# Causal attention with the keys on the partitions: scores kept, shifted and exponentiated in SBUF

## The chip, the cores and the metric

The kernel runs on one core of one Trainium2 chip. The metric is the device time of one execution in microseconds; lower is better. Three runs are shown for the kernel before, with a median of 1417.24 us.

## What is computed

Four layers on x of shape (1, 2048, 128), all in float32, each added to x: a causal softmax attention with 16 heads of 64, a mixture of experts, a linear attention and the mixture again. The change touches the first layer alone. Cut to what matters:

```python
x = layernorm(x)                      # (1, 2048, 128)
K, Q, V = (einsum('bpd,ihd->biph', x, W) for W in (W_K, W_Q, W_V))   # i: 16 heads, h: 64
scores = einsum('biph,biqh->biqp', K, Q)
scores = where(tril, scores, -1e10)   # key p <= query q
attn = softmax(scores / sqrt(64), axis=-1)
z = einsum('biph,biqp->biqh', V, attn)
x0 = x0 + einsum('bqf,df->bqd', z.transpose(0, 2, 1, 3).reshape(b, q, -1), W_O)
```

## The kernel before, in words

`attention` (L47 to L500) first takes the layer norm of x, transposes the weights and x, and then loops over 8 pairs of heads; a pair fills the 128 rows of TensorE's array with 2 x 64. For each pair the projections K and Q (L485) go through PSUM; ScalarE rounds them to the high part (L378, L380), VectorE forms what the rounding lost (L314, L317), and SP copies Q's parts to the other half of the partitions (`second_copies`, L211 to L218). A score is then two matmuls, K with Q's high part (L438) and with Q's low part (L441); on the diagonal a third adds the mask (L440). V is projected last (L494).

The queries lie on the partitions. A unit is one head and one tile of 128 queries, 32 units a pair; its keys come in chunks of up to 512, cut at the diagonal. In a ring of 5 PSUM banks the scores wait while VectorE takes each chunk's maximum (L265) and then the row's (L268, or L263 for one chunk); ScalarE takes the exponential out of PSUM with that maximum as its bias and sums as it goes (L358). As the value product needs the keys on the partitions, TensorE transposes the probabilities 128 by 128 (L451), ScalarE copies one head's to SBUF (L365), VectorE the other's (L274), and TensorE multiplies with V (L468). ScalarE takes z out (L369), TensorE multiplies with W_O laid out block by block so that each head has its own output columns (L476), and VectorE adds each head's output to x, scaled by the reciprocal of its sums (L284, L293).

The order is written out by hand in `issue_order`: every engine's program runs through one list of items, and takes its own from it. The transposes and value products of one step are dealt among the scores of later ones (`back_of`, `spread`), and the projections of the next pair among the last ones. SP issues the second copies of the first pair, then `fetch` (weights and scratch of the later layers, L1148 to L1157), then the other pairs' second copies. GpSimd makes the identity and the mask and then does nothing until the later layers. Behind the last pair VectorE takes the statistics of x that the next layer needs (L301, L305).

Two places of the later layers are read below, for prices: in linear attention GpSimd forms an outer product (L968) while VectorE multiplies (L990) and normalizes (L982); in the mixture VectorE copies an expert's weights within SBUF (L757).

Of the kernel before, what the change touches and what calls it, by code (L numbers as in the profile page):

```python
# [14 lines left out]
P = 128  # L15
BANK = 512
# [29 lines left out]

def attention(nc, shp, keep, x_in, w_k, w_q, w_v, w_o, fetch):  # L47
# [4 lines left out]
    RING = 5  # L52
    STEPS = NT // 2
    UNITS = 4 * STEPS
    SLOTS = 8

    def row(u):
        return u // 4 * 2 + u % 4 // 2

    def chunks(u):  # L60
        return row(u) // TPC + 1

    def width(u, c):
        return min(BANK, (row(u) + 1) * P - c * BANK)

    first_chunk = [sum(chunks(b) for b in range(u)) for u in range(UNITS + 1)]
    N_SC = first_chunk[UNITS]
    first_group = [j * (j + 1) // 2 for j in range(STEPS + 1)]
    N_GR = first_group[STEPS]
    N_PJ = 2 * NC  # L70
    N_V = NC


    V_FIRST = N_SC + N_PJ
    V_BANKS = [RING - 2, RING - 1] * (N_V // 2)
    BANKS = [use % RING for use in range(V_FIRST)] + V_BANKS

    def back_of(j):  # L80
        items = []
        for g in range(j + 1):
            items += [("turn", j, 0, g), ("turn", j, 1, g)]
            if g:
                items += [("value", j, g - 1), None]
        return items + [("value", j, j), None, ("leave", j)]

    def spread(items, weights):

        ends = [round(len(items) * sum(weights[:i]) / sum(weights)) for i in range(len(weights) + 1)]  # L90
        return [items[a:b] for a, b in zip(ends, ends[1:])]

    def slot_weights(n, opens):

        w = [1] * n
        return [0] * ((n + 1) // 2) + w[(n + 1) // 2:] if opens and n > 1 else w

    def exp_slot(c, ne):
        return max(c - 1, 0)

    LATE = 4

    def issue_order(projections):
        order, rest = [], []
        for w in range(UNITS + 1):
            ns = chunks(w) if w < UNITS else 0
            ne = chunks(w - 1) if w else 0
            opens = w % 4 == 1 and w > 4
            fill = []
            if opens:  # L110
                j = w // 4 - 1
                lens = [max(chunks(u) if u < UNITS else 0, chunks(u - 1)) for u in range(w, w + 4)]
                items = back_of(j)
                fill = [rest[:2], rest[2:3], rest[3:4], rest[4:]] if len(rest) > 2 else [rest]
                if j < STEPS - 2 and chunks(4 * (j + 2)) == NC:
                    items, rest = items[:-LATE], items[-LATE:]
                else:
                    rest = []
                rest = rest + [("out", j), ("add", j)]
                dealt = spread(items, [v for i, n in enumerate(lens) for v in slot_weights(n, i == 0)])  # L120
            for k in range(max(ns, ne)):
                if k < ns:
                    order.append(("score", w, k))
                if opens and k == 0:
                    order.append(("sums", j))
                order += fill.pop(0) if fill else []
                order += dealt.pop(0) if w > 4 else []
                order += [("exp", w - 1, c) for c in range(ne) if exp_slot(c, ne) == k]
        j = STEPS - 1
        if not projections:  # L130
            order += [("sums", j), ("out", j - 1), ("add", j - 1)] + back_of(j) + [("out", j), ("add", j)]

            return [it for item in order for it in ([item, ("stats", item[1])] if item and item[0] == "add" else [item])]
        order += [("project", 0), ("sums", j), ("project", 1), ("out", j - 1), ("add", j - 1), ("low", 0)]
        for i, items in enumerate(spread(back_of(j), [1] * (N_PJ - 2))):
            order += [("project", i + 2)] + items + [("low", i + 1)]
        values = [("vproject", m) for m in range(N_V)]
        return order + values[:1] + [("low", N_PJ - 1)] + values[1:2] + [("out", j), ("add", j)] + values[2:]

    order, last_order = ([it for it in issue_order(projections) if it] for projections in (True, False))  # L140
    opening = [(step, i) for i in range(N_PJ) for step in ("project", "low")] + [("vproject", m) for m in range(N_V)]

    with ExitStack() as ctx:
# [9 lines left out]
        ps = [ctx.enter_context(nc.psum_tensor(f"at_ps{i}", [P, BANK], F32)) for i in range(8)]  # L153
        ring = ps[:RING]
        turn_ps = ps[RING:RING + 2]
        z_ps = ps[RING + 2][:, 0:2 * P]
        o_ps = [ps[RING + 2][:, 2 * D:4 * D], ps[RING + 2][:, 0:2 * D]]

        stats = sb("stats", [P, NT, 6])
# [1058 lines left out]
```

## Time and profile before

| | |
|---|---|
| median of 3 runs | 1417.24 us (1416.24 to 1417.28) |
| the profiled execution | 1418.09 us |
| its span, first to last instruction | 1416.4 us |
| mean granted TensorE clock | 0.943 of full speed |
| busy in the span | TensorE 88%, VectorE 68%, ScalarE 56%, GpSimd 10% |
| DMA moved | 41.07 MB, mean 29 GB/s |

PE is TensorE's matmuls, PEld its weight loads, DVE VectorE, ACT ScalarE, POOL GpSimd, SPq SyncE's DMA queue. L12 is line 12 of the kernel. In a row of groups, the names are output<-input, then partitions x elements and type, then how often; busy time and the mean time of one; and the idle time of the engine just before them with what ended it. Matmuls overlap one another, so that their mean time is longer than the distance from one to the next. A float32 matmul shows as two instructions.

### The profile page before, as it was taken

To read this page: it belongs to the slowest core of one execution; us is meant where nothing else is said; L and a number is where in the kernel's file an instruction comes from. 1 tells how busy PE (TensorE), PEld (TensorE's weight loads), DVE (VectorE), ACT (ScalarE), POOL (GpSimd) and SP (SyncE) were. 2 spreads that over 40 slices of the span, in tenths; PEclk is the share of its full clock that TensorE was granted. 3 is DMA by queue.
4 is the path that set the end of the run, shared out by engine and by line. 5 is a ranking of instruction groups with operands and counts; after the bars stand their busy time and mean duration, and the time that the engine had idled before them with its cause. 6 is when DMAs were issued, how large, how long until landed. Compare 5 with 4: busy or idle time off the path is not lost. (4 is left out here: it accounts for less than half of the span.)

```text
span 1416.4 us, 22644 instructions
## 1 busy us (share of the span) xinstructions
PE 1241.6 (88%) x7936; PEld 856.4 (60%) x7936; DVE 959.1 (68%) x2284; ACT 793.5 (56%) x2146; POOL 144.2 (10%) x174
## 2 busy tenths in 40 slices
PE   5999999999999999999999999999996294886285
PEld 3666666666667666666666576666664292443285
DVE  5776777677767767776777677667764263998254
ACT  5766566666657666666666666666652162232043
POOL 1000000000000000000000000000000553553433
PEclk9999999999999999999999999999996596997588
DMA  3950200020001002000200020020000121000023
GB/s 102 140 133 1 60 1 1 1 60 1 1 22 39 1 1 60 1 1 1 60 1 1 16 46 1 0 60 1 1 1 1 49 64 47 0 0 0 27 59 95
DMA packets 52677, 41.07 MB, mean 29 GB/s; under 512 B 14177, under 2 KB 41442, under 8 KB 52578
## 3 DMA queue, kind: packets, MB, share of 16 engines
q1 hardware_dynamic: 50018, 34.50, 11.6%
q0 software_dynamic: 2560, 5.26, 1.1%
q8 instruction: 60, 0.98, 0.3%
q14 instruction: 39, 0.32, 0.1%
HBM read 13.49 MB, written 9.48 MB: 16 GB/s over the span
## 5 line engine op out<-in xcount | busy, mean ns | idle before, releaser
L265 DVE TENSOR_REDUCE at_cmax<-at_ps 128x1 f32<-128x512 f32 (+3 forms) x576 | 350.0, 619 | 169.0 <-PE at_ps L441 167.5
L358 ACT ACTIVATE at_prob<-at_ps,at_nmax 128x512 f32<-128x512 f32 (+3 forms) x640 | 391.8, 622 | 56.4 <-DVE at_nmax L268 53.6
L451 PE MATMUL at_ps<-ident,at_prob 128*128 128x128 f32 x2176 | 307.2, 275 | 19.0 <-DVE at_probT L274 9.6
L451 PEld LDWEIGHTS at_ps<-ident,at_prob 128*128 128x128 f32 x2176 | 249.1, 140 | 91.5 <-issue 25.5
L468 PE MATMUL at_ps<-at_probT,at_v 128*64 128x256 f32 (+1 forms) x2304 | 295.0, 379 | 3.9 <-DVE at_probT L274 3.3
L365 ACT ACTIVATE at_probT<-at_ps 128x512 f32<-128x512 f32 (+1 forms) x288 | 165.3, 574 | 228.0 <-PE at_ps L451 226.5
L438 PE MATMUL at_ps<-at_k_st,at_q_parts 128*128 128x512 f32 (+3 forms) x640 | 283.4, 443 | 8.2 <-ACT at_prob L358 7.2
L441 PE MATMUL at_ps<-at_k_st,at_q_parts 128*128 128x512 f32 (+3 forms) x640 | 251.1, 394 | 0.0
L274 DVE COPY at_probT<-at_ps 128x512 f32<-128x512 f32 (+1 forms) x288 | 189.2, 657 | 69.3 <-PE at_ps L451 66.9
L468 PEld LDWEIGHTS at_ps<-at_probT,at_v 128*64 128x64 f32 x2304 | 141.7, 136 | 129.7 <-issue 51.4
L438 PEld LDWEIGHTS at_ps<-at_k_st,at_q_parts 128*128 128x128 f32 x640 | 120.8, 189 | 87.3 <-ACT at_prob L358 50.6
L358 ACT ACTIVATION_READ_ACCUMULATOR at_prob<-at_ps,at_nmax 128x1 f32 x640 | 130.4, 204 | 0.0
L441 PEld LDWEIGHTS at_ps<-at_k_st,at_q_parts 128*128 128x128 f32 x640 | 124.5, 195 | 1.5
L646 POOL IOTA f_xn<- 128x16 uint32 x2 | 0.4, 186 | 1078.2 <-POOLq L504 1069.5
L293 DVE SCALAR_TENSOR_TENSOR x<-at_ps,at_rinv,x 128x128 f32<-128x128 f32 x256 | 77.8, 346 | 21.1 <-PE at_ps L476 18.4
L797 ACT ACTIVATE f_hT<-f_ps,f_wfix 128x128 f32<-128x128 f32 x192 | 54.7, 370 | 35.6 <-PE f_ps L842 35.6
L476 PE MATMUL at_ps<-at_wo_bd,at_zT 128*128 128x256 f32 x256 | 67.1, 384 | 2.0 <-ACT at_zT L369 2.0
L835 PE MATMUL f_ps<-ident,f_xs 128*128 128x128 f32 x48 | 14.3, 299 | 56.7 <-DMA f_xs<-slots_in 56.7
L440 PE MATMUL at_ps<-at_maskb,at_identb 128*128 128x128 bf16 x256 | 58.9, 230 | 0.0
L757 DVE COPY f_wfix<-wall 128x1156 f32 x48 | 37.1, 773 | 27.3 <-issue 26.4
L842 PE MATMUL f_ps<-f_xsT,f_wfix 128*128 128x128 f32 x384 | 55.2, 291 | 0.1
L476 PEld LDWEIGHTS at_ps<-at_wo_bd,at_zT 128*128 128x128 f32 x256 | 46.4, 189 | 13.5 <-ACT at_zT L369 7.9
(184 smaller groups left out, 1254.0 us busy)
## 6 DMA issues: line engine op xcount, KB each, us to landing
at_q_parts<-at_q_parts SPq DMA_DIRECT2D x64, 256.0 KB, 4.3
f_xs<-slots_in SPq DMA_DIRECT2D x48, 64.5 KB, 1.9
slots_in<-zeros SPq DMA_DIRECT2D x2, 1536.0 KB, 19.0
wall<-in_L_ffn_w_dram SPq DMA_DIRECT2D x1, 2048.0 KB, 18.9
wall<-in_L_ffn_w_dram SPq DMA_DIRECT2D x4, 512.0 KB, 6.6
f_got<-slots_out SPq DMA_DIRECT2D x8, 256.0 KB, 3.6
out_dram<-x SPq DMA_DIRECT2D x4, 256.0 KB, 2.4
slots_out<-f_ys,f_back POOLq DMA_INDIRECT x48, 2.2
```

The lines of the kernel that those rows point to most:

```text
L265: dve.tensor_reduce(cmax[:, u % SLOTS, c:c + 1], bank, AX.X, ALU.max).then_inc(s_cmax, 1)
L274: dve.tensor_copy(probT[1][n % 2][:, 0:w], turn_ps[1][:, 0:w]).then_inc(s_probT[1], 1)
L293: last = dve.scalar_tensor_tensor(x[:, 2 * j + i, :], o_ps[i][:, h * D:(h + 1) * D], rinv[:, j % 2, 2 * i + h:2 * i + h + 1], x[:, 2 * j + ...
L358: act.activation(prob[j % 2][u % 4][:, c * BANK:c * BANK + w], ring[k % RING][:, 0:w], ACT.Exp, bias=nmax[:, u % SLOTS:u % SLOTS + 1], acc ...
L365: act.activation(probT[0][n % 2][:, 0:w], turn_ps[0][:, 0:w], ACT.Copy).then_inc(s_probT[0], 1)
L438: pe.matmul(bank[:, 0:w], q_hi[h][:, r * P:(r + 1) * P], keys, start=True, stop=False)
L440: pe.matmul(bank[:, w - P:w], identb[:, :], maskb[:, :], start=False, stop=False)
L441: last = pe.matmul(bank[:, 0:w], q_lo[h][:, r * P:(r + 1) * P], keys, start=False, stop=True)
L451: last = pe.transpose(turn_ps[h][:, b * P:(b + 1) * P], prob[j % 2][2 * i + h][:, t * P:(t + 1) * P], ident[:, :])
L468: last = pe.matmul(z_ps[rows, to:to + w], v[:, t, rows], probT[h][n % 2][:, 2 * P * b:2 * P * b + w], start=t == 0, stop=last_tile)
L476: last = pe.matmul(o_ps[i], zT[j % 2][:, i * P:(i + 1) * P], wo_bd[:, pair, :, :].rearrange("f h d -> f (h d)"), start=True, stop=True)
L842: last = pe.matmul(ps[2 + c % 2][:, f * P:(f + 1) * P], wfix[k][:, f * P:(f + 1) * P], xsT[k][:, :], start=True, stop=True)
```

## The change

The layout is turned: the keys lie on the partitions and 512 queries of both heads side by side in the columns, so that no probability is transposed. As a softmax now runs across partitions, the maximum and the sum can't be taken along the columns. For each chunk g of 512 queries (4 a pair, 32 in all) and each tile t of 128 keys up to the diagonal:

- TensorE writes the scores of both heads to a pair of PSUM banks (a ring of 3 pairs); ScalarE copies them to a store in SBUF of 16896 columns ("keep"), where they stay.
- VectorE takes the elementwise maximum over the tiles ("max"), one instruction a tile, both inputs in SBUF.
- After the last tile TensorE transposes these 128 x 1024 maxima ("turn"), VectorE reduces them ("peak"), TensorE spreads the negative result over all partitions with a matmul ("shift"), and ScalarE copies it to SBUF.
- GpSimd adds the shift to each kept tile in place ("sub"), ScalarE takes the exponential in place ("exp"), VectorE adds the tiles up ("sum"), TensorE multiplies with V ("value").
- TensorE sums the 128 partitions ("total"), VectorE takes the reciprocal of 512 columns and multiplies z by it on the way out of PSUM ("leave"); the output product of both heads is one matmul a query tile, and VectorE adds it to x. Mask and identity are float32r now, and the output weights need no zeros between them.
- Low parts and second copies are made chunk by chunk for K and Q together; `fetch` is issued after the second of them.
- A planner, `attention_plan`, gives each step an engine, a length in us and what it follows, plays this through and writes down each engine's order. The order is fixed then; the waits are on semaphores.

```diff
+    for u, (g, t) in enumerate(units):
+        part = width(g, t) / BANK
+        held = before[u] is not None and units[before[u]]
...
+        step(("max", g, t), "dve", 0.08 + 1.07 * part, ("act", "keep", g, t),
+             g > 1 and ("pe", "turn", g - 2))
+        step(("sub", g, t), "pool", 0.2 + 1.9 * part, ("act", "shift", g))
+        step(("exp", g, t), "act", 0.16 + 0.73 * part, ("pool", "sub", g, t))
+        step(("sum", g, t), "dve", 0.08 + 1.07 * part, ("act", "exp", g, t),
+             g and ("pe", "total", g - 1))
...
+        step(("total", g), "dve", 0.65, ("pe", "total", g))
...
+    urgent = {"pe": ["total", "out", "turn", "shift", "vproject", "same", "project", "score", "value"],
+              "act": ["shift", "vproject", "high", "keep", "exp"],
+              "dve": ["peak", "total", "leave", "add", "low", "max", "sum"], "pool": ["sub"], "sp": ["second"]}
...
+                for n, (_, g) in enumerate(order["sp"]):
+                    sp.wait_ge(s_lo, g + 1)
+                    for h in range(2):
...
+                        sp.dma_start(q[there, :, :].bitcast(F32), q[here, :, :].bitcast(F32)).then_inc(s_second[g % 2], 16)
+                    if n == 1:
+                        fetch(sp)
...
+                for _, g, t in order["pool"]:
+                    if t == 0:
+                        pool.wait_ge(s_shift, g + 1)
+                    rows = scores_of(g, t)
+                    pool.tensor_tensor(rows, rows, shift[g % 2][:, :, skip(g, t):BANK], ALU.add).then_inc(s_sub, 1)
...
+                    if kind == "max":
+                        t = it[2]
+                        full = width(g, 1) == BANK
+                        if t == 0 and full:
+                            continue
...
+                            dve.tensor_tensor(top[:, :, :], scores_of(g, 0), rows, ALU.max).then_inc(s_max, 1 + t)
...
+                        some = top[:, :, skip(g, t):BANK]
+                        dve.tensor_tensor(some, some, rows, ALU.max).then_inc(s_max, 1)
+                    elif kind == "peak":
...
+                        some = esum[:, :, skip(g, t):BANK]
+                        dve.tensor_tensor(some, some, rows, ALU.add).then_inc(s_sum, 1)
+                    elif kind == "total":
+                        dve.wait_ge(s_total, g + 1)
+                        dve.reciprocal(rinv[:, :], o_ps[:, :]).then_inc(s_rinv, 1)
+                    elif kind == "leave":
...
+                        dve.tensor_tensor(zT[g % 2][:, :], z_ps[:, :], rinv[:, :], ALU.mult).then_inc(s_zT, 1)
...
+                        act.wait_ge(s_score, u + 1)
+                        if before[u] is not None:
+                            act.wait_ge(s_value, before[u] + 1)
+                            act.wait_ge(s_sum, before[u] + 1)
+                        act.activation(scores_of(g, t), ring[use_of[("score", g, t)] % RING][:, :, 0:w], ACT.Copy).then_inc(s_kept, 1)
...
+                        act.wait_ge(s_sub, unit(g, t) + 1)
+                        rows = scores_of(g, t)
+                        act.activation(rows, rows, ACT.Exp).then_inc(s_exp, 1)
...
-                            tiles = [(t, i) for t in (2 * g, 2 * g + 1) for i in range(2) if t <= 2 * j + i]
-                            for b, (t, i) in enumerate(tiles):
-                                last = pe.transpose(turn_ps[h][:, b * P:(b + 1) * P],
-                                                    prob[j % 2][2 * i + h][:, t * P:(t + 1) * P], ident[:, :])
...
+                        for h in range(2):
+                            part = slice(DH * h, DH * (h + 1))
+                            last = pe.matmul(z_ps[part, skip(g, t):BANK], v[:, t, part], rows[:, h, :],
+                                             start=t == 0, stop=t == tiles(g) - 1)
```

## Rows read from the trace of the kernel before

**Rows 1.** The page, busy time of each engine.
```profile
PE 1241.6 (88%) x7936; PEld 856.4 (60%) x7936; DVE 959.1 (68%) x2284; ACT 793.5 (56%) x2146; POOL 144.2 (10%) x174
```
**Rows 2.** Busy time by stretch: start:end, length, engines with counts, granted clock, DMA.
```profile
21.50:1075.40 1053.90, 1016.86 (x6656) 685.48 (x6656) 751.27 (x1648) 681.31 (x1795) 0.00 (x0) 1.00 0.12 24
1075.40:1416.40 341.00, 217.45 (x1232) 164.44 (x1232) 198.50 (x581) 103.35 (x336) 139.13 (x156) 0.77 0.12 35
```
**Rows 3.** Groups by line and form, the costliest of TensorE.
```profile
L451 PE MATMUL at_ps<-ident,at_prob 128*128 128x128 f32 x2176 | 307.2, 275 | 19.0 <-DVE at_probT L274 9.6 <-ACT at_probT L365 8.3
```
**Rows 4.** Timeline of TensorE: start us, length us, what.
```profile
570.94 0.40 PE L438 MATMUL at_ps<-at_k_st,at_q_parts 128*128 128x512 f32 x1
571.17 0.40 PE L441 MATMUL at_ps<-at_k_st,at_q_parts 128*128 128x512 f32 x1
...
1061.93 1.08 PE L468 MATMUL at_ps<-at_probT,at_v 128*64 128x256 f32 x8
1062.95 1.09 PE L451 MATMUL at_ps<-ident,at_prob 128*128 128x128 f32 x8
```
**Rows 5.** Groups by line and form, ScalarE.
```profile
L365 ACT ACTIVATE at_probT<-at_ps 128x512 f32<-128x512 f32 x224 | 133.9, 598 | 176.7 <-PE at_ps L451 175.2
...
L1036 ACT ACTIVATE li_ex<-li_neg 128x256 f32<-128x256 f32 x16 | 6.7, 418 | 0.0
```
**Rows 6.** Groups by line and form, VectorE with one input in PSUM.
```profile
L274 DVE COPY at_probT<-at_ps 128x512 f32<-128x512 f32 x224 | 153.7, 686 | 52.1 <-PE at_ps L451 51.0
...
L314 DVE TENSOR_TENSOR at_k_st<-at_ps,at_k_st 64x512 fp32r<-64x512 f32 x64 | 44.1, 689 | 7.6 <-ACT at_k_st L378 6.2
...
L274 DVE COPY at_probT<-at_ps 128x384 f32<-128x384 f32 x64 | 35.5, 554 | 17.2 <-PE at_ps L451 15.9
...
L990 DVE TENSOR_TENSOR li_prod<-li_sums,li_qk 128x1152 f32<-128x1152 f32 x16 | 21.6, 1350 | 3.4 <-PE li_sums L1074 3.4
```
**Rows 7.** Groups by line and form, VectorE with its input in SBUF.
```profile
L757 DVE COPY f_wfix<-wall 128x1156 f32 x48 | 37.1, 773 | 27.3 <-issue 26.4 <-DVE f_slot_e L746 0.9
...
L284 DVE RECIPROCAL at_rinv<-at_rsum 128x4 f32<-128x4 f32 x48 | 8.5, 178 | 1.7
...
L1004 DVE RECIPROCAL li_den<-li_den 128x16 f32<-128x16 f32 x16 | 4.0, 253 | 0.5
...
L707 DVE RECIPROCAL f_rstd<-f_rstd 128x4 f32<-128x4 f32 x8 | 1.2, 151 | 2.6 <-ACT f_rstd L782 2.6
```
**Rows 8.** Linear attention: timeline of VectorE and GpSimd; L982's shortest, median, longest in ns.
```profile
1214.68 1.35 DVE L990 TENSOR_TENSOR li_prod<-li_sums,li_qk 128x1152 f32<-128x1152 f32 x1
1215.94 1.20 DVE L982 TENSOR_SCALAR li_xn<-x,li_mv,li_rstd 128x128 f32<-128x128 f32 x1
...
1214.84 2.21 POOL L968 TENSOR_TENSOR li_outer<-li_qk,li_v 128x1152 f32<-128x1152 f32 x1 [2.43 <-DVE li_qk L994]
...
L982 DVE TENSOR_SCALAR li_xn<-x,li_mv,li_rstd x16: 340/1195/1205, 1188.7 to 1279.3; 128x128 f32<-128x128 f32 x8, 128x128 f32 x8
```
**Rows 9.** Groups by line and form, GpSimd.
```profile
L968 POOL TENSOR_TENSOR li_outer<-li_qk,li_v 128x1152 f32<-128x1152 f32 x16 | 35.5, 2222 | 44.1 <-DVE li_qk L994 44.1
...
L962 POOL TENSOR_TENSOR li_state<-li_state,li_fresh 128x144 f32<-128x144 f32 x16 | 7.9, 491 | 1.7 <-POOL li_fresh L958 1.0
L955 POOL TENSOR_TENSOR x<-x,li_bo_all 128x128 f32 x12 | 5.5, 458 | 0.0
```
**Rows 10.** SP's queue: first and last issue of the fetch; the page's row of second copies.
```profile
38.60 1.02 SPq L1148 DMA_DIRECT2D slots_in<-zeros  x1
...
86.87 0.69 SPq L1157 DMA_DIRECT2D wall<-in_L_ffn_b_dram  x1
...
at_q_parts<-at_q_parts SPq DMA_DIRECT2D x64, 256.0 KB, 4.3
```
**Rows 11.** Busy time by stretch behind attention and in linear attention; columns as rows 2.
```profile
1075.00:1100.00 25.00, 12.65 (x54) 10.48 (x54) 12.98 (x54) 6.21 (x12) 1.50 (x3) 0.52 0.01 1
...
1220.00:1240.00 20.00, 17.07 (x57) 8.48 (x58) 19.19 (x31) 5.70 (x21) 10.77 (x13) 0.91 0.00 1
```

More of the change, by code:

```diff
@@ L51, in attention @@
     SCALE = float(DH) ** -0.5
[L52 to L138, printed above, removed]
@@ L140, in attention @@
-    order, last_order = ([it for it in issue_order(projections) if it] for projections in (True, False))
-    opening = [(step, i) for i in range(N_PJ) for step in ("project", "low")] + [("vproject", m) for m in range(N_V)]
+    CHUNKS = PAIRS * NC
+    order, tiles, skip, width, first_unit, place, before = attention_plan(PAIRS, NC, TPC)
+    uses = [it for it in order["pe"] if it[0] in ("score", "turn", "shift", "project", "vproject")]
+    use_of = {it: n for n, it in enumerate(uses)}
+    reads = {"score": 0, "turn": 0, "shift": 0, "project": 0, "vproject": 0}
@@ L143, in attention @@
+    reader = []
+    for it in uses:
+        reads[it[0]] += 1
+        reader.append((it[0], reads[it[0]]))
     with ExitStack() as ctx:
@@ L321, in _ @@
-                run(opening, 0, 0)
-                for pair in range(PAIRS - 1):
-                    run(order, pair, pair + 1)
-                run(last_order, PAIRS - 1, PAIRS)
+                    elif kind == "low":
+                        cols = slice(g % NC * BANK, (g % NC + 1) * BANK)
+                        bank = ring[use_of["project", g] % RING]
+                        dve.wait_ge(s_hi, g + 1)
+                        for h in range(2):
+                            here, there = slice(DH * h, DH * (h + 1)), slice(DH * (1 - h), DH * (2 - h))
+                            q = q_st[g % 2][h]
+                            dve.scalar_tensor_tensor(q[here, 1, :], bank[here, 1, :], SCALE, q[here, 0, :].bitcast(F32),
+                                                     ALU.mult, ALU.subtract)
+                            last = dve.tensor_tensor(k_st[h][there, cols], bank[here, 0, :], k_st[h][here, cols].bitcast(F32), ALU.subtract)
+                        last.then_inc(s_lo, 1)
@@ L394, in _ @@
             @block.tensor
             def _(pe):
[L396 removed]
+                pe.wait_ge(s_const, 1)
                 src = []
@@ L410, in _ @@
                 pe.wait_ge(s_setcp, N_SET)
-                def free_bank(use, pair, made):
-                    same = [u for u in range(len(BANKS)) if BANKS[u] == BANKS[use]]
-                    before = max([u for u in same if u < use], default=None)
-                    if before is None:
-                        before, made = max(same), made - 1
-                    if before >= V_FIRST:
-                        pe.wait_ge(s_v, N_V * made + before - V_FIRST + 1)
-                    elif before >= N_SC:
-                        pe.wait_ge(s_lo, N_PJ * made + before - N_SC + 1)
-                    else:
-                        pe.wait_ge(s_exp, N_SC * pair + before + 1)
@@ L497, in _, with free_bank @@
-                run(opening, 0, 0, True)
-                for pair in range(PAIRS - 1):
-                    run(order, pair, pair + 1, False)
-                run(last_order, PAIRS - 1, PAIRS, False)
+                pe.wait_ge(s_const, 4)
+                def free_bank(use):
+                    if use < RING:
+                        return
+                    kind, count = reader[use - RING]
+                    if kind == "score":
+                        pe.wait_ge(s_kept, count)
+                    elif kind == "turn":
+                        pe.wait_ge(s_low, count)
+                    elif kind == "shift":
+                        pe.wait_ge(s_shift, count)
+                    elif kind == "project":
+                        pe.wait_ge(s_lo, count)
+                    else:
+                        pe.wait_ge(s_v, count)
```

523 lines of the change are left out of this document (284 added, 239 removed).

## The prediction

> **What bounds the kernel now.** I read the page's busy table first: TensorE is busy for 88% of the span, VectorE for 68%, ScalarE for 56%, GpSimd for 10% [rows 1]. An average over stages says little, so the second view cuts the span at the end of attention. From 21.5 to 1075.4 us, the attention loop, TensorE is busy 1016.9 of 1053.9 us at the full granted clock, VectorE 751.3, ScalarE 681.3 and GpSimd not at all; the remaining 341.0 us are the later layers [rows 2]. The change touches the first stretch alone, so I carry the 341 us over. The groups by line say what TensorE does there: the transposes of the probabilities (L451) cost 307.2 us and every softmax copy exists to feed or drain them [rows 3]. So the loop is bound by TensorE, and the change takes its largest group away. The question is which engine is next.
>
> A measurement of this kernel can tell about 0.2% from no change. The profiled execution took 1418.09 us for a span of 1416.4, so 1.7 us lie around the span; the median of the runs, 1417.24, is 0.85 us below it. I sum against the span and convert at the end.
>
> **The change part by part.** I count in full units: one key tile of 128 against 512 queries for both heads, 1024 columns. Per pair the causal triangle has 40 units worth 34 full ones; over 8 pairs 320 units, 272 full ones, 278528 columns.
>
> TensorE loses the 2176 transposes [rows 3]. What stays: four score passes of 512 columns per full unit, which start 0.23 us apart, 272 x 0.92 = 250 us; the value product, 1024 column-heads as in the eight instructions that take 1.02 us, 277 us [rows 4]. Projections, masks, V, output, the turning of the maxima, the shift and the totals are some 290 us by the same prices. About 820 us: no longer the bound. The clock is a matter for the rivals.
>
> ScalarE: keep (PSUM to SBUF) costs 598 ns at 512 columns [rows 5], so about 1.02 us a unit; the exponential 418 ns at 256 from SBUF, so about 1.06. With 320 fixed parts: 285 + 297 us, plus 128 projection copies of 0.59 us, 76, 32 shifts of 1.02, 33, and V 16: at most 710 us. Not the bound, hidden beside the rest.
>
> VectorE: the maximum and the sum are now tensor-tensor instructions with both inputs in SBUF. The 1152-column form takes 1350 ns and its successor starts 1.26 us after it [rows 6, 8], so 1.04 ns a column and 0.06 us fixed, 0.15 us where it isn't overlapped. First tiles are skipped: 584 instructions, 499712 columns, 520 + 35 = 556 us, and 8 plain copies, 5 us: 561 us. Low parts stay, 128 x 0.689 = 88 us; 32 peak reductions of 1024 columns at 1.22 us are 39 [rows 6]; leave and add 44; statistics 7. The reciprocal is new in size: 512 columns where there were 4. The rows give 178 ns for 4 and 253 ns for 16, or 151 and 253 with the smallest form, so 6.3 to 8.5 ns a column [rows 7]: 3.4 to 4.6 us each, I take 4.0, 128 us where the written plan allots 0.65 us each. VectorE's sum is 867 us.
>
> GpSimd: 320 subtractions, in fact additions of the negative shift, of 278528 columns. The 1152-column form, whose inputs are repeated elements, takes 2222 ns, the plain 144- and 128-column forms 491 and 458 [rows 9]. Through the large form a column is 1.72 ns, through the two plain ones 2.06. Bounds 556 and 636 us; neither form is the one needed, so I take about the middle, 598 us, 2.15 us for a full unit. In sentences apart: the Trainium skill, GPSIMD Engine Reference, section "Performance versus the Vector engine", has 4497 ns for an addition over 2048 fp32 columns, which as an estimate is 2.25 us a unit and would add some 25 us.
>
> **The contention.** The timeline of linear attention shows the one thing that decides. The TENSOR_SCALAR of L982 has a minimum of 340 ns and a median of 1195: one starts at 1215.94, GpSimd's product runs from 1214.84 to 1217.05, and L982 ends at 1217.14 [rows 8]. It waits out the whole GpSimd instruction. The L990 product, with one input in PSUM and one in SBUF, takes 1.35 us beside GpSimd, no more than its columns ask for. What distinguishes the blocked one? A copy from SBUF of 1156 columns takes 773 ns [rows 7], 0.67 ns a column with its fixed part in it, while from PSUM 128 further columns (384 to 512) add 132 ns, 1.03 each [rows 6]: from SBUF VectorE draws about two elements in the time of one. L982 is of that SBUF-to-SBUF class. The new max and sum also draw two elements at a time from SBUF, one from each input. No row has such an instruction beside a GpSimd one, so the price is bounded by nothing (they run side by side) and by all of it (the two take turns). I take all of it, since the nearest row, L982, shows a full wait and not a slower pace. The Trainium skill, SBUF — State Buffer, section "Who interferes with whom", says a VectorE instruction with two SBUF inputs contends with a GpSimd instruction that reads SBUF, under an exclusive lock for the whole instruction; with it the sum is the one below, without it that of the first rival.
>
> The turn-taking pair costs 561 + 598 = 1159 us. Each handover loses the 0.09 us overlap between instructions, 584 x 0.09 = 53. VectorE's other 306 us read PSUM and lie beside GpSimd; they are free unless both stand still.
>
> Where neither can run: (a) The start. The first maximum needs a projection, high, low, the second copy (4.3 us to landing [rows 10]), a score and a keep: 21.5 + 1.7 + 2.4 + 2.8 + 5.5 + 2 = 36 us. (b) The fetch of weights moves ahead of the third chunk's second copy on SP's queue. It issued from 38.60 to about 87.6 us [rows 10], so that copy lands near 89 us. Chunks 0 and 1 are 9 full units, 4.3 us each, done near 80; chunk 2 needs 12 us of maxima and 6 us of turning before its first subtraction. I take 15 us, bounds 0 and 30. (c) The keep on ScalarE waits for the value product and the sum of the unit whose place it takes, with exponentials queued behind it. Storage holds 16.5 full units and the fourth chunk has 14.5; no subtraction can start before its last maximum, which waits for chunk 2 to leave. Draining some two units and the chain turn, peak, shift, copy (0.9 + 1.2 + 1.8 + 1.0 us and waits) leave about 8 us idle, 8 times: 64 us; bounds 0 and 150, since both ends depend on an order fixed for lengths that don't hold. (d) The end: exponential, sum, totals, reciprocal, leave, output, add, statistics, 11 us.
>
> 36 + 1159 + 53 + 15 + 64 + 11 = 1338 us to the end of attention, against 1075.4: +263. Span 1679, execution 1681, median 1680 us.
>
> **The rivals.**
> First, faster: VectorE and GpSimd don't disturb each other. Then VectorE bounds: 36 + 867 + 28 + 64 + 11 = 1006 us, span 1347, time about 1348 us. For it: L990 ran undisturbed. Against: L982. It decides as soon as the pair's overlap is real for more than 263 of GpSimd's 598 us. Chance 0.18.
> Second, sharing by element and not by instruction: GpSimd leaves some cycles of the shared path unused (1 column in 1.72 to 2.06 ns needs two reads), so that the pair ends near 1000 us instead of 1212: about 1470 us. Against it: L982 did not finish slowly, it finished only after the other's end. Chance 0.08.
> Third, TensorE's clock: with 820 us of work in 1300 its granted clock could fall to 1.2 GHz, as in the stretch behind attention where it is 0.52 [rows 11]. Doubled, it would be 1640 us and the bound: about 2030 us. Against it: in linear attention gaps are as common and the clock is 0.91 to 1.00. Chance 0.03.
> My forecast of turn-taking: 0.70; 0.01 for anything else.
>
> **How the numbers follow.** Turn-taking alone: with GpSimd at 556, no handover loss and little idling, 36 + 1117 + 0 + 30 + 11 = 1194, time 1536; with 636, 100 us of handovers and 150 of idling, 36 + 1197 + 100 + 30 + 150 + 11 = 1524, time 1866, but all at once is unlikely; its own range is 1560 to 1790. The range over the cases takes in the second rival and the upper half of the first: 1350 to 1790. Faster 0.18, the same 0.01, slower 0.81.
>
> **What would show it.** Right: max and sum on VectorE with a mean well over 1.2 us for 1024 columns though their engine isn't short of data, many near 2 to 3 us, or GpSimd's additions over 2.3; reciprocals near 4 us; granted clock near 1; TensorE under 70% busy. Wrong: max and sum at 1.2 us while GpSimd runs beside them; or the wait before GpSimd and VectorE both being on ScalarE or TensorE, which would make the order written by the plan the bound; or an idle stretch of tens of us once per pair.

## The result and the profile after

The changed kernel takes 1834.65 us (median of 4 runs, 1830.6 to 1837.76) against 1417.26 us before (4 runs, 1416.24 to 1419.08): a ratio of 1.2937, 95% interval 1.2921 to 1.2953. It is slower, as forecast, but 155 us slower than the 1680 us forecast and 45 us above the range. (Every ratio below is taken over executions in the chip's faster state, so that it can differ a little from the quotient of the two medians.)

The busy times of the page answer to [rows 1]:

```profile
PE 1248.3 (68%) x5632; PEld 737.6 (40%) x5632; DVE 1460.3 (80%) x1516; ACT 772.4 (42%) x1168; POOL 998.6 (55%) x494
```

Cut where attention ends, as in [rows 2] (start:end, length, busy PE, PEld, DVE, ACT, POOL with their counts, granted clock, DMA share, GB/s):

```profile
21.50:1487.50 1466.00, 1022.24 (x4343) 564.97 (x4341) 1252.05 (x880) 660.08 (x817) 856.20 (x320) 0.81 0.08 17
1487.50:1828.80 341.30, 217.39 (x1232) 164.81 (x1232) 198.95 (x582) 103.49 (x336) 138.90 (x156) 0.77 0.13 35
```

The later layers cost what they cost before (341.3 us against 341.0). Attention alone grew, by 412 us where 263 were forecast. TensorE is no longer the bound and ScalarE is not either; VectorE is busy for 1252 of 1466 us where its work was summed to 867.

The groups by line and form say where that comes from: the 1024-column sum (L343) and maximum (L321), the reciprocal, and GpSimd's additions (L286).

```profile
L343 DVE TENSOR_TENSOR at_esum<-at_esum,at_kept 128x1024 f32<-128x1024 f32 x168 | 362.9, 2160 | 2.8
L321 DVE TENSOR_TENSOR at_peak<-at_peak,at_kept 128x1024 f32<-128x1024 f32 x168 | 324.5, 1932 | 13.5 <-ACT at_kept L401 9.4
L346 DVE RECIPROCAL at_rinv<-at_o 128x512 f32<-128x512 f32 x32 | 107.3, 3353 | 58.6 <-PE at_o L515 58.3
```
```profile
L286 POOL TENSOR_TENSOR at_kept<-at_kept,at_shift 128x1024 f32<-128x1024 f32 x224 | 651.6, 2945 | 615.1 <-ACT at_shift L406 615.1
```

A mean of 2160 ns mixes short and long ones. The timelines of the two engines at one boundary of a chunk show them (start us, length us, what, idle before it). GpSimd:

```profile
843.63 33.47 POOL L286 TENSOR_TENSOR at_kept<-at_kept,at_shift 128x1024 f32<-128x1024 f32 x12 [25.51 <-ACT at_shift L406]
909.25 6.99 POOL L286 TENSOR_TENSOR at_kept<-at_kept,at_shift 128x1024 f32<-128x1024 f32 x3 [32.15 <-ACT at_shift L406]
```

VectorE in the same stretch:

```profile
861.53 3.41 DVE L343 TENSOR_TENSOR at_esum<-at_esum,at_kept 128x1024 f32<-128x1024 f32 x1
864.87 3.39 DVE L321 TENSOR_TENSOR at_peak<-at_peak,at_kept 128x1024 f32<-128x1024 f32 x1
868.18 3.35 DVE L343 TENSOR_TENSOR at_esum<-at_esum,at_kept 128x1024 f32<-128x1024 f32 x1
...
878.11 1.21 DVE L343 TENSOR_TENSOR at_esum<-at_esum,at_kept 128x1024 f32<-128x1024 f32 x1
879.24 1.21 DVE L321 TENSOR_TENSOR at_peak<-at_peak,at_kept 128x1024 f32<-128x1024 f32 x1
880.38 1.21 DVE L343 TENSOR_TENSOR at_esum<-at_esum,at_kept 128x1024 f32<-128x1024 f32 x1
...
889.56 0.68 DVE L375 SCALAR_TENSOR_TENSOR at_q_st<-at_ring,at_q_st 64x512 fp32r<-64x512 f32 x1
...
892.38 3.36 DVE L346 RECIPROCAL at_rinv<-at_o 128x512 f32<-128x512 f32 x1
...
898.60 0.69 DVE L352 TENSOR_TENSOR at_zT<-at_z,at_rinv 128x512 f32<-128x512 f32 x1
899.21 0.41 DVE L321 TENSOR_TENSOR at_peak<-at_peak,at_kept 128x256 f32<-128x256 f32 x1
```

And one line of ScalarE, the keep that this last maximum reads:

```profile
889.55 0.38 ACT L401 ACTIVATE at_kept<-at_ring 128x256 f32<-128x256 f32 x1
```

Until 877.1 (843.63 + 33.47) GpSimd adds, and the three VectorE instructions shown take about 3.4 us: one GpSimd addition and their own 1.2. One that starts in the middle of an addition waits for the rest of it alone, so that values between 1.7 and 2.8 us stand there too. Behind 877.1 GpSimd has no addition left, and the same instruction takes 1.21 us. Then, from 889.6 on, VectorE does its PSUM work (low parts, reciprocal, leave), and GpSimd still stands: it resumes at 909.25. The last maximum of the chunk, which the next shift needs, could have started at 889.9, when its keep had ended, but stands behind this work in VectorE's list and starts at 899.21. This is the part that the prediction missed. Over the whole trace the 171 maxima and sums of 1024 columns with no addition beside them average 1216 ns, the 229 with one 2655 ns (up to 3427); the additions average 2377 ns alone (32) and 3040 beside a maximum or sum (192).

### The profile page after: what moved, and what is told of

Its sections match the earlier page's. It is cut to its first block and busy times, and to the rows that moved or that the text cites. A ratio compares the mean times of both kernels' runs of the same rounds, so it can differ in the third digit from the quotient of the medians.

```text
span 1828.8 us, 17099 instructions
## 1 busy us (share of the span) xinstructions
PE 1248.3 (68%) x5632; PEld 737.6 (40%) x5632; DVE 1460.3 (80%) x1516; ACT 772.4 (42%) x1168; POOL 998.6 (55%) x494
## 5 line engine op out<-in xcount | busy, mean ns | idle before, releaser
L286 POOL TENSOR_TENSOR at_kept<-at_kept,at_shift 128x1024 f32<-128x1024 f32 (+1 forms) x320 | 856.2, 2714 | 615.1 <-ACT at_shift L406 615.1
L401 ACT ACTIVATE at_kept<-at_ring 128x1024 f32<-128x1024 f32 (+1 forms) x320 | 283.2, 896 | 603.6 <-PE at_ring L476 263.8
L343 DVE TENSOR_TENSOR at_esum<-at_esum,at_kept 128x1024 f32<-128x1024 f32 (+3 forms) x264 | 452.7, 1715 | 5.6
L321 DVE TENSOR_TENSOR at_peak<-at_peak,at_kept 128x1024 f32<-128x1024 f32 (+3 forms) x264 | 428.1, 1621 | 20.6 <-ACT at_kept L401 14.9
L507 PE MATMUL at_z<-at_kept,at_v 128*64 128x512 f32 (+3 forms) x1280 | 354.6, 655 | 57.9 <-ACT at_kept L411 57.5
L473 PE MATMUL at_ring<-at_q_st,at_k_st 128*128 128x512 f32 (+3 forms) x640 | 282.1, 441 | 139.9 <-ACT at_kept L401 97.6
L411 ACT ACTIVATE at_kept<-at_kept 128x1024 f32<-128x1024 f32 (+1 forms) x320 | 290.2, 925 | 91.1 <-POOL at_kept L286 90.7
L476 PE MATMUL at_ring<-at_q_st,at_k_st 128*128 128x512 f32 (+3 forms) x640 | 268.3, 419 | 0.0
L473 PEld LDWEIGHTS at_ring<-at_q_st,at_k_st 128*128 128x128 f32 x640 | 135.7, 212 | 313.1 <-ACT at_kept L401 175.8
L507 PEld LDWEIGHTS at_z<-at_kept,at_v 128*64 128x64 f32 x1280 | 79.0, 156 | 209.2 <-issue 108.0
L346 DVE RECIPROCAL at_rinv<-at_o 128x512 f32<-128x512 f32 x32 | 107.3, 3353 | 58.6 <-PE at_o L515 58.3
L476 PEld LDWEIGHTS at_ring<-at_q_st,at_k_st 128*128 128x128 f32 x640 | 136.4, 213 | 15.4 <-issue 0.2
L484 PEld LDWEIGHTS at_ring<-ident,at_peak 128*128 128x128 f32 x256 | 39.3, 181 | 105.5 <-issue 103.8
```

What stands on the lines that cost most here:

```text
L286: pool.tensor_tensor(rows, rows, shift[g % 2][:, :, skip(g, t):BANK], ALU.add).then_inc(s_sub, 1)
L321: dve.tensor_tensor(some, some, rows, ALU.max).then_inc(s_max, 1)
L343: dve.tensor_tensor(some, some, rows, ALU.add).then_inc(s_sum, 1)
L346: dve.reciprocal(rinv[:, :], o_ps[:, :]).then_inc(s_rinv, 1)
L401: act.activation(scores_of(g, t), ring[use_of[("score", g, t)] % RING][:, :, 0:w], ACT.Copy).then_inc(s_kept, 1)
L411: act.activation(rows, rows, ACT.Exp).then_inc(s_exp, 1)
```

## Where the 1466 us went

I took the start and end of every addition on GpSimd and of every maximum and sum on VectorE, formed the union of these intervals ("turns": the time in which at least one of the two is running; not the step "turn" of the change), and split what is left between the first and the last of them: time in which VectorE runs something else of attention ("VectorE alone"), and time in which neither engine does ("neither"). With the start (first such instruction at 37.1) and the end (10.1 us behind the last) these add up to the end of attention: 37.1 + 1176.6 + 164.2 + 99.5 + 10.1 = 1487.5. All in us, from the profiled execution, the median of all runs beside it:

| kernel | end of attention | turns | VectorE alone | neither | median |
|---|---|---|---|---|---|
| forecast | 1338 | 1212 | 0 | 79 | 1680 |
| after | 1487.5 | 1176.6 | 164.2 | 99.5 | 1834.65 |
| fetch_late | 1465.4 | 1176.5 | 164.2 | 77.3 | 1807.75 |
| recip_copy | 1438.8 | 1175.2 | 122.3 | 97.6 | 1781.56 |
| plan_total | 1456.9 | 1170.9 | 169.6 | 70.0 | 1798.96 |
| plan_turns | 1546.7 | 1175.8 | 168.3 | 155.4 | 1887.91 |
| keep_15k | 1529.2 | 1168.5 | 207.7 | 105.5 | 1872.99 |
| pool_memset | 1084.5 | 749.4 | 172.3 | 115.4 | 1429.06 |

The first six measured rows keep both kinds of instruction as the change has them. Their turns agree within about 8 us, whatever the order and the storage: this term is the work itself, and the time varies with the other two. GpSimd's waits are longer than those two together, because VectorE has maxima and sums to do in them: GpSimd stands still for more than 3 us at 24 places between its additions, 568 us in all, and 316 us of these pass with maxima or sums, 160 with other work of VectorE.

## The experiments

**Do the two engines exclude each other by their reads of SBUF?** Four kernels take one of the two readers away, each in another manner. The first leaves out the maximum and the sum (constants in their place) and reduces each tile along its columns instead: the same columns, one SBUF input.

```diff
-dve.tensor_tensor(some, some, rows, ALU.max).then_inc(s_max, 1)
+dve.tensor_reduce(junk[:, 0, unit(g, t) % 40, :], rows, AX.X, ALU.max).then_inc(s_max, 1)
```

> Every maximum and every sum of the changed kernel becomes a reduction over the same columns of the same kept tile, with the same waits: one input in SBUF instead of two, a result of two columns. The maximum and the sum are left out (constants in their place), GpSimd's additions stay as they are. Turn-taking of two-input VectorE instructions and GpSimd's: the 1024-column reductions take 1.2 us whether GpSimd runs or not, GpSimd's additions fall from 3.0 to about 2.4 us, and the time falls to 1400 to 1550. Rival, VectorE is slowed by any traffic in SBUF (ScalarE's and TensorE's too): the reductions beside GpSimd stay at 2 to 3 us and the time within 50 us of 1835.

Measured: 1482.53 us, ratio 1.0459 (1.0436 to 1.0481). By line and form, VectorE's replacement of the sum, and GpSimd's addition:

```profile
L347 DVE TENSOR_REDUCE at_junk<-at_kept 128x2 f32<-128x1024 f32 x168 | 203.5, 1212 | 14.5 <-ACT at_kept L415 12.4 <-DVE at_junk L347 0.5
```
```profile
L287 POOL TENSOR_TENSOR at_kept<-at_kept,at_shift 128x1024 f32<-128x1024 f32 x224 | 525.3, 2393 | 480.9 <-ACT at_shift L410 480.9
```

Neither engine disturbs the other now, at the same columns. But attention still ends at 1140.9, later than the 1075.4 of before.

The second reads the maximum's new tile from PSUM, and TensorE's ring then waits for the maximum too:

```diff
-dve.tensor_tensor(some, some, rows, ALU.max).then_inc(s_max, 1)
+bank = ring[use_of["score", g, t] % RING][:, :, 0:width(g, t)]
+dve.tensor_tensor(some, some, bank, ALU.max).then_inc(s_max, 1)
```

> The maximum takes its new tile from the PSUM bank (after ScalarE's copy, the bank is held until both are done) and only the running maximum from SBUF: one input in SBUF. The sum is as it was. Turn-taking only for two SBUF inputs: maxima take 1.2 us beside GpSimd, sums still up to 3.4, time down by 100 to 250 us, 1590 to 1730. Rival, any read of SBUF by VectorE collides: maxima stay at 1.9 us mean, time within 30 us of 1835 or above it for the banks held longer.

Measured: 1637.63 us, ratio 1.1551 (1.153 to 1.1571): 197 us less than after. By line and form, sum and maximum:

```profile
L344 DVE TENSOR_TENSOR at_esum<-at_esum,at_kept 128x1024 f32<-128x1024 f32 x168 | 355.7, 2117 | 7.3 <-ACT at_kept L412 3.7
L322 DVE TENSOR_TENSOR at_peak<-at_peak,at_ring 128x1024 f32<-128x1024 f32 x168 | 203.7, 1212 | 25.9 <-ACT at_kept L402 22.2 <-DVE at_peak L318 0.9
```

One kernel, one engine, the same operation class and size: the maximum with one input from PSUM is undisturbed, the sum with two from SBUF is not. The expectation of "sums still up to 3.4" was missed by one sum of 8.90 us and one of 15.76; the last section shows the longer one.

The third gives the subtraction to VectorE, so that GpSimd does nothing.

```diff
-step(("sub", g, t), "pool", 0.2 + 1.9 * part, ("act", "shift", g))
+step(("sub", g, t), "dve", 0.08 + 1.07 * part, ("act", "shift", g))
```

> The addition of the shift moves from GpSimd to VectorE, planner's row included; GpSimd does nothing in the loop. VectorE gets 320 more instructions, about 302 us. Turn-taking: every 1024-column instruction takes 1.2 us, VectorE 1170 us of work plus what it idles, time 1620 to 1750, faster than with GpSimd's help. Rival, the slow instructions come from something other than GpSimd: means stay near 2 us and the time is over 2000.

Measured: 1658.38 us, ratio 1.1691 (1.1658 to 1.1724): 176 us faster although one engine now does the work of two. Sum and addition by line and form:

```profile
L321 DVE TENSOR_TENSOR at_kept<-at_kept,at_shift 128x1024 f32<-128x1024 f32 x224 | 271.9, 1218 | 7.5 <-ACT at_shift L406 7.3
L343 DVE TENSOR_TENSOR at_esum<-at_esum,at_kept 128x1024 f32<-128x1024 f32 x168 | 204.6, 1218 | 0.6 <-ACT at_kept L411 0.4
```

With turns, GpSimd's help is worth less than nothing: an addition costs both engines 2.38 us there, and 1.22 on VectorE alone. The planner makes a new order for this kernel and for the one before; below, a new order alone moves the time by 36 us down or 53 up, well under the 176 and 197 us of these two.

The fourth changes not one VectorE instruction or list. GpSimd writes each kept tile and reads none; the subtraction is left out.

```diff
-pool.tensor_tensor(rows, rows, shift[g % 2][:, :, skip(g, t):BANK], ALU.add).then_inc(s_sub, 1)
+pool.memset(rows, 0.0).then_inc(s_sub, 1)
```

> GpSimd writes zeros into each kept tile (memset) instead of adding the shift, so it still writes 1024 columns but reads none; the subtraction is left out. Theory (what excludes the two engines is that both read SBUF through one shared path): a maximum or sum of 1024 columns takes 1.22 us whether or not GpSimd is running, and the time falls to 1450 to 1500 us or below if the memset is quicker than the addition. Rival (any GpSimd instruction on SBUF excludes it, writes too): VectorE's instructions beside GpSimd still average over 2 us, 1600 us or more.

Measured: 1429.06 us, ratio 1.0075 (1.0055 to 1.0096). By line and form on GpSimd, then VectorE:

```profile
L286 POOL MEMSET at_kept<- 128x1024 f32 x224 | 202.2, 952 | 813.2 <-ACT at_shift L406 813.2
```
```profile
L343 DVE TENSOR_TENSOR at_esum<-at_esum,at_kept 128x1024 f32<-128x1024 f32 x168 | 204.8, 1219 | 3.0 <-ACT at_kept L411 0.2
L321 DVE TENSOR_TENSOR at_peak<-at_peak,at_kept 128x1024 f32<-128x1024 f32 x168 | 204.4, 1216 | 17.7 <-ACT at_kept L401 13.8
```

The two-input instructions of L321 and L343 are back at 1.22 us with GpSimd writing beside them; no writing delays them. What shuts them out is a GpSimd instruction that also reads SBUF. The Trainium skill, SBUF — State Buffer, section "Who interferes with whom", says just this ("not with one that only writes it"), and this run agrees. It also shows how much the arrangement could give: with 0.95 us in place of the subtraction and no contention, this kernel comes out about level with the kernel before (0.8% slower).

**What else is on the path?** The next five are about the 149 us of attention between the forecast of 1338 and the 1487.5 measured. First the fetch of weights, moved from behind the second chunk's copy to behind the fourth's.

```diff
-if n == 1:
+if n == 3:
     fetch(sp)
```

> The fetch of the later layers' weights is issued after the fourth second copy instead of the second. The gap of 33 us at 66 us, in which neither VectorE's pair nor GpSimd runs, should go down to under 10 us: 1835 falls by 20 to 33 us. Rival, the gap is the chain of chunk 2 and not the copy: no change within 5 us.

Measured: 1807.75 us, ratio 1.275 (1.2727 to 1.2773), 27 us less. In after's DMA queue the second copy of chunk 2 stands behind the fetch, and VectorE stands still from 69 to 94 us:

```profile
79.81 0.58 SPq L1193 DMA_DIRECT2D wall<-in_L_ffn_b_dram  x1
80.43 4.62 SPq L263 DMA_DIRECT2D at_q_st<-at_q_st  x4
```
```profile
94.28 3.36 DVE L346 RECIPROCAL at_rinv<-at_o 128x512 f32<-128x512 f32 x1 [25.16 <-PE at_o L515]
```

Without that wait "neither" is 22 us shorter, and the other two terms are unchanged.

Then the reciprocal, left out, a copy from PSUM in its place:

```diff
-dve.reciprocal(rinv[:, :], o_ps[:, :]).then_inc(s_rinv, 1)
+dve.tensor_copy(rinv[:, :], o_ps[:, :]).then_inc(s_rinv, 1)
```

> The reciprocal of 512 columns (3.35 us, 32 times) is left out: a copy from PSUM, about 0.69 us, stands in its place, and z is not divided by its sums. Everything else, the order too, is as in the changed kernel (1834.65 us). Theory: VectorE's work apart from maximum and sum is not hidden beside GpSimd's additions, because GpSimd has then mostly run out of additions and waits for the next shift; then the 32 x 2.66 = 85 us come off nearly whole, 1745 to 1765 us. Rival, my prediction's reading (this work lies beside GpSimd and is free, and the idle time comes from storage and the order): at most 15 us come off, 1820 to 1835 us.

Measured: 1781.56 us, ratio 1.2573 (1.2552 to 1.2594). 53 of the 85 us came off, between the two theories and nearer to the first. The share fits the table: of the 270.4 us of other work that VectorE does between the first and the last of the turns in after, 164.2 (61%) ran alone, and 0.61 x 85 = 52.

The storage, 15360 columns in place of 16896:

```diff
-KEEP_COLS = 16896
+KEEP_COLS = 15360
```

> The changed kernel with a store for kept scores of 15360 columns in place of 16896, 15 full units in place of 16.5; the planner makes a new order for it. Theory (turns and VectorE's uncovered work bound, storage does not): within 15 us of 1834.65. Rival (the idle time of GpSimd, 615 us waiting for the shift, comes from storage that comes free too late): 1.5 units fewer cost each of the 8 long chunks at least 1.5 turns of 3.4 us, 40 us or more, 1875 us and over.

Measured: 1872.99 us, ratio 1.3219 (1.3197 to 1.3241): 38 us more, 2 us short of what the rival asked for. "VectorE alone" grew by 44 us, and the turns did not. So the first theory falls. That it is the storage itself, which sets how long before the next shift GpSimd runs dry, is not shown apart from the new order that the planner made for it: the next two runs move the time as much by the order alone.

Last, the planner's lengths. The reciprocal first:

```diff
-step(("total", g), "dve", 0.65, ("pe", "total", g))
+step(("total", g), "dve", 3.3, ("pe", "total", g))
```

> The planner's length for the reciprocal is 3.3 us, what it takes, in place of 0.65; nothing else is edited, so only the order of each engine's list changes. Theory (turns, storage and VectorE's work in the open bound, and the list is good enough): within 20 us of 1834.65. Rival (the idle time of GpSimd comes from an order written for a reciprocal of 0.65 us): 30 us or more come off, below 1805.

Measured: 1798.96 us, ratio 1.2678 (1.2657 to 1.2699), 36 us less: the rival holds. One wrong length in the plan cost 36 us (31 us between the two profiled executions), and nearly all of it was in "neither" (99.5 to 70.0).

And lengths that allow for the turns:

```diff
-step(("max", g, t), "dve", 0.08 + 1.07 * part, ("act", "keep", g, t),
+step(("max", g, t), "dve", 0.1 + 1.5 * part, ("act", "keep", g, t),
-step(("sub", g, t), "pool", 0.2 + 1.9 * part, ("act", "shift", g))
+step(("sub", g, t), "pool", 0.2 + 2.17 * part, ("act", "shift", g))
```

(with the sum edited as the maximum is.)

> The planner's lengths are set nearer to what the turns give: 2.37 us in place of 2.1 for a subtraction of 1024 columns, 1.6 in place of 1.15 for a maximum or sum. Theory (the instructions exclude one another whatever the list): the sum of the two engines' exclusive work stays near 1177 us, and the time within 30 us of 1834.65. Rival (the order is the larger cause): 40 us or more come off, below 1795.

Measured: 1887.91 us, ratio 1.3308 (1.3286 to 1.333), 53 us more. Both theories had the time wrong; of the first, the turns held at 1175.8. The list came out worse; a likely reason, not tested, is that longer average lengths are no model of two engines that exclude each other.

**Can the change be mended?** Three more kernels leave nothing out of the computation.

Both reads from PSUM: the running sum too is kept in a pair of PSUM banks, which leaves two pairs for the ring, and ScalarE copies it out once a chunk. The maximum from PSUM and the late fetch are in it.

```diff
-RING = 3
+RING = 2
...
-some = esum[:, :, skip(g, t):BANK]
+some = esum_ps[:, :, skip(g, t):BANK]
```

> No maximum or sum has two inputs in SBUF any more: the maximum reads the scores from PSUM, the running sum is kept in PSUM and copied out by ScalarE once a chunk (0.9 us, 32 times), the ring has 2 pairs of banks instead of 3, and the weights are fetched two chunks later. Nothing is left out. Theory: turn-taking goes (no instruction of 1024 columns on VectorE over 1.35 us, GpSimd's additions at 2.39), VectorE's 870 us and its idle time remain, as in the run with one input (1482.53), less the 27 us of the late fetch: 1440 to 1475 us. Rival 1: a PSUM output or accumulation contends too, then it stays near 1610 (what late fetch and the maximum from PSUM give together). Rival 2: the ring of 2 pairs makes scores wait for keep and maximum: 1500 to 1560 with VectorE waiting for TensorE.

Measured: 1543.74 us (1534.65 to 1567.56), ratio 1.0874 (1.0836 to 1.0912). The time is in the range of the last of the rivals; the profiled execution, from which the rows below are, is the longest of the four, 1567.56 us. One sentence of my expectation was untrue: the sum that opens a long chunk still adds two kept tiles, 24 times, and it shows the contention beside the undisturbed rest (L340 against L346):

```profile
L346 DVE TENSOR_TENSOR at_esum_ps<-at_esum_ps,at_kept 128x1024 f32<-128x1024 f32 x168 | 206.5, 1229 | 27.9 <-ACT at_kept L419 24.4
...
L340 DVE TENSOR_TENSOR at_esum_ps<-at_kept 128x1024 f32<-128x1024 f32 x24 | 64.1, 2672 | 9.5 <-issue 8.3 <-ACT at_kept L419 0.2
```

Its longest group of VectorE waits, where after has 10.0 us:

```profile
DVE at_q_st L378 <- ACT at_k_st L427: 89.7, 16, 7.7
```

These are low parts that wait for ScalarE's rounding of a projection, and not for TensorE directly, as that rival had it; that the smaller ring is what delays them was not tested alone.

To this the second adds totals in 8 columns: TensorE sums with one column of ones, VectorE takes the reciprocal of 128 x 8 (0.2 us), TensorE spreads it and ScalarE copies it.

```diff
-dve.reciprocal(rinv[:, :], o_ps[:, :]).then_inc(s_rinv, 1)
+dve.reciprocal(rq[:, :], o_ps[:, 0:2 * TPC]).then_inc(s_rinv, 1)
```

> The same, and the reciprocal is taken of 8 columns in place of 512: TensorE sums with one column of ones so that the totals of a chunk stand in 128 x 8, VectorE takes their reciprocal (about 0.2 us), TensorE spreads it over the partitions (8 matmuls), ScalarE copies it to SBUF. The plan allots the additions 2.17 us in place of 1.9. Theory (VectorE's other work is on the path): 32 x (3.35 - 0.2) = 101 us come off the kernel with both in PSUM, so 1340 to 1375 us, faster than the kernel before (1417). Rival: GpSimd's additions (about 640 us) with their waits for the shift, or the longer chain from the last sum to leave, become the bound: 1400 us or more, not faster than before.

Measured: 1511.08 us (1498.03 to 1522.08), ratio 1.069 (1.0623 to 1.0758). 33 us came off between the medians where 101 were expected (the four executions of each kernel spread over 33 and 24 us), so that theory falls. Two pairs in the middle of attention, one row each:

```profile
752.90:890.60 137.70, 121.88 (x662) 73.90 (x660) 99.82 (x107) 88.87 (x112) 83.52 (x40) 0.95 0.07 16
620.90:752.90 132.00, 119.12 (x660) 71.70 (x658) 97.22 (x106) 89.15 (x112) 83.61 (x40) 0.97 0.07 17
```

TensorE is busy 241 of 269.7 us, VectorE 197 and GpSimd 167. The rival's time (1400 us or more) came true; of its two reasons, GpSimd as the bound does not fit, as it is busy for 62% of this stretch. TensorE is the fullest engine again, at about 120 us a pair against 1016.9 / 8 = 127 in [rows 2], but at 89% of the stretch, where the kernel before had 96% of its own; how much of the rest is the longer chain from the last sum to leave, the rival's other reason, was not tested.

The third goes back to three pairs in the ring and the sum in SBUF, with the rest of the second (but the plan's 1.9 for the additions):

```diff
-RING = 2
+RING = 3
...
-some = esum_ps[:, :, skip(g, t):BANK]
+some = esum[:, :, skip(g, t):BANK]
```

> The changed kernel with the maximum read from PSUM, the later fetch, and the reciprocal of 8 columns spread by TensorE, but the sum stays in SBUF and the ring keeps its 3 pairs of banks. Nothing is left out. Maximum from PSUM and late fetch together would give about 1610 (1637.63 less 27). Theory (the sum still takes turns with GpSimd, the reciprocal lay in the open for six tenths of its price): 1610 less 60 to 100, 1510 to 1550 us. Rival (the ring of 2 pairs was what held the kernel with both in PSUM at 1511, more than the sum's turns would have): below 1500.

Measured: 1577.28 us, ratio 1.1121 (1.1103 to 1.114). Above both ranges, and 66 us above the second: the sum's turns, back in this kernel, cost more than the ring of two pairs does, as far as the two plans can be compared.

No version that computes everything beats the kernel before; the best is 6.9% above it.

## Why the prediction was right and wrong

**Turn-taking held.** The nearest row, L982, had been read rightly, and the transfer from it to a tensor-tensor instruction was right. The turns measure 1176.6 us against 1159 + 53 = 1212, but that the sum came so near is partly luck. Undisturbed, the additions take 644 us in all (one_input) where 598 were taken and 636 was the upper bound, and the maxima and sums 586 (pool_memset) where 561 were summed, together 71 us more. The handovers, priced at 53 us of loss, lose nothing: the turns are 53 us shorter than 644 + 586 = 1230, since each instruction still overlaps its neighbour a little. The first rival (no disturbance) falls with max_from_psum, where the two kinds stand in one trace. The second (sharing by element) falls with the timeline: 1.21 us alone, about 3.4 us where a whole addition is waited out, and turns near the full sum. The third (clock) does not bound: TensorE is busy 1022 of 1466 us. But its granted clock is 0.81, not near 1 as the forecast's own signs had it.

**The step that failed** is the sentence "VectorE's other 306 us read PSUM and lie beside GpSimd; they are free unless both stand still". The size was about right: 285 us measured, and the 21 us between are the reciprocal's, 107 us for 128. They can lie beside GpSimd undisturbed (the reciprocal takes 3351 ns beside additions and 3354 without), but of the 270.4 us between the first and the last of the turns only 106 lay beside them; in 164.2 us they ran alone while GpSimd stood still. The reason is in the timelines: GpSimd gets its additions of a chunk done in one run (12 in 33.5 us) and then waits 32 us for the next shift. The waits on GpSimd, with sum, number and longest:

```profile
POOL at_kept L286 <- ACT at_shift L406: 615.1, 25, 46.9
```

That shift needs VectorE's last maximum, the peak and TensorE, so whatever stands before that maximum in VectorE's list lies in the open. I had priced GpSimd's idle stretch by the chain from last maximum to shift alone. 1338 + 164 for the work in the open + 20 for more idling than forecast, less the 35 us by which turns fell short, gives 1487, what was measured.

**The idle terms.** (b) and (c), 15 + 64 = 79 us, are 99.5 in the trace. The fetch stood for 22 to 27 us (15 taken, within its bounds), the chunk boundaries for the rest, about 75, where 64 were taken. The start (37.1 against 36) and the end (10.1 against 11) held, and so did the later layers. The reciprocal measured 3353 ns, where 4.0 us was taken and 3.4 was the lower end. Here too part of the loss is the order: with the reciprocal at its true length in the plan, 36 us come back.

**The first rival's number** would have been wrong as well. VectorE's work was summed to 867 us, and one_input shows 860.0 from 21 us on. But it ended attention at 1140.9, not 1006, since 281 us of that passed beside this work, where the rival's terms allow 139. Even with the turns gone the change would have been slower than before: 1482 us and not 1348.

**TensorE** was the second number to fail, off the path in this kernel. I counted 820 us as left of 1016.9; after has 1022, at the lower clock of 0.81, pool_memset 882 at 0.93, both_psum_spread 988 with matmuls of its own. Counted from one start to the next in pool_memset, the value product takes 280 us (277 summed) and the rest beside the scores 276 (about 290), but the scores 325, where 250 were summed: the 0.23 us that I took hold between two score passes, and a pass of 512 columns that a value product follows takes a median of 0.33. So the layout saved TensorE less than it seemed.

## What to carry to other kernels

Before work is put on GpSimd beside VectorE, look at what both read from SBUF. A VectorE instruction that draws two elements at a time from SBUF, as a tensor-tensor with two SBUF inputs (1024 columns, 1216 ns alone) or a plain copy within SBUF (1024 columns, 630 ns alone), took turns with GpSimd's additions here, and their times add, so that GpSimd's help must be cheaper than VectorE doing it itself. With one input in PSUM, or as a reduction of one tile, it did not. (GpSimd's additions read two tiles from SBUF and its memset none; a GpSimd instruction with one SBUF input was not tried.)

Work called hidden needs the other engine to have work in that very stretch: ask what that engine waits for, and whether the work hidden stands before it in a list. A planner's order hangs on its lengths in both directions (0.65 for 3.35 us cost 36 us, lengths nearer to the measured averages cost 53), so a new order has to be measured like any other change. And "busy" removed from the bound counts only with what the new layout puts back.

## What the runs showed that was not expected

- A memset of 1024 float32 columns on GpSimd takes 952 ns and does not delay a VectorE instruction with two SBUF inputs (1219 ns); an in-place addition takes 2377 to 2393 ns and does.
- The number of inputs does not decide alone. The 8 copies of 1024 columns that open a short chunk's sum have one input, in SBUF, and they wait too: shortest, median and longest in after are 1215, 1736 and 1744 ns; where GpSimd only writes (pool_memset), they are

```profile
L339 DVE COPY at_esum<-at_kept x8: 628/630/687, 57.8 to 981.1; 128x1024 f32<-128x1024 f32 x8
```

- In after the two engines alternate: where both have 1024-column instructions ready, each gets one in about 3.35 us, so the engine with the shorter instructions loses most (1.22 to 3.4 us, against 2.38 to 3.4), and no instruction of VectorE waits for more than one whole addition (the longest maximum or sum takes 3427 ns). But this is not always so. In max_from_psum one sum waits until GpSimd has no addition left, through the one running and seven more:

```profile
906.65 15.76 DVE L338 TENSOR_TENSOR at_esum<-at_kept 128x1024 f32<-128x1024 f32 x1
```
```profile
901.37 19.95 POOL L286 TENSOR_TENSOR at_kept<-at_kept,at_shift 128x1024 f32<-128x1024 f32 x10
```

  The profiled executions of max_from_psum, both_psum and plan_total have five such waits of 7.7 to 15.8 us, one of them a copy with one input (L339, 10.11 us). Each is the first instruction of a chunk's sum; why it does not get its turn is open.
- A reciprocal of 512 columns takes 3353 ns, 6.5 ns a column and over five times a tensor-tensor's 1.2 (1024 columns, 1216 ns), and the cost goes by columns: 8 columns take 205 ns.
